# Joining layer 0 to layer 1: residual by TensorE, a two-step projection, values scaled by ScalarE, edge powers moved

## What was changed

The residual of the second half is added in PSUM by TensorE, as a product of the identity with `hn`, ahead of the projection; the projection of that half goes first with `ctx0` and then with the last chunk's part. VectorE's statistics and centring read that slot directly. The second statistics of half 0, and GpSimd's inverse deviation for them, move behind the scaling and the addition of chunk 14. `d1` goes to `acc`, so the values' slots hold no term of it, and the values of half 1 no longer wait for the maximum. Two groups of nine dummy products (identity with identity) are added on TensorE. ScalarE scales the values, block by block, where VectorE did it in one operation. Edge powers: before, chunk 0 ahead of the second transposed half, chunks 1 and 2 next, 3 to 7 behind the exponentials; now chunks 0 to 4 behind the scaled values, 5 and 6 behind `negative(0)`, 7 ahead of layer 2.

```diff
-EDGES_EARLY = 3
+EDGES_EARLY = 5
+WARM1 = 9
 # GpSimd, layer 0
-                if m in (O0_AT // 2 - 1, CHUNKS0 - 2):
+                if m == O0_AT // 2 - 1:
                     inverse_deviation(0)
...
+            inverse_deviation(0)
 # TensorE, end of layer 0
+                pe.wait_ge(S["biased"], 1)
+                pe.wait_ge(S["e0_done"], UNITS0 - 2)
+                late = range(T // 2, T)
+                for b in late:
+                    bs = slice(b * P, (b + 1) * P)
+                    mm(slot[0][:, bs], ident[:], hn[:, bs], start=(b == late[0]), stop=False)
                 values(CHUNKS0 - 1)
+                pe.wait_ge(S["ctx0_added"], CHUNKS0 - NH - 1)
+                for b in late:
+                    bs = slice(b * P, (b + 1) * P)
+                    mm(slot[0][:, bs], ctx0[:, bs], wT[:, WO, :], start=False, stop=False)
                 pe.wait_ge(S["ctx0_read"], CHUNKS0)
-                pe.wait_ge(S["ctx0_added"], CHUNKS0 - NH - 1)
-                for t in range(T // 2, T):
-                    bs, of_half = slice(t * P, (t + 1) * P), slice(t * P - HALF, (t + 1) * P - HALF)
-                    mm(slot[0][:, bs], ctx0[:, bs], wT[:, WO, :], start=True, stop=False)
+                for b in late:
+                    bs, of_half = slice(b * P, (b + 1) * P), slice(b * P - HALF, (b + 1) * P - HALF)
                     last = mm(slot[0][:, bs], part0[:, (CHUNKS0 - 1) % 2, of_half], wT[:, WO, :],
-                              start=False, stop=True)
+                              start=False, stop=(b == late[-1]))
 # TensorE, layer 1
-                    h_transposed(1, i, acc[:].rearrange("p i c -> p (i c)"))
+                    h_transposed(1, i, sums)
...
-                    project_T(1, slot[1], wa1[:, 1:2].broadcast_to((P, P)), i).then_inc(S["d1_psum"], 1)
+                    project_T(1, sums, wa1[:, 1:2].broadcast_to((P, P)), i).then_inc(S["d1_psum"], 1)
                     project_T(1, slot[2], wa1[:, 0:1].broadcast_to((P, P)), i).then_inc(S["s1_psum"], 1)
-                    if i == 0:
-                        pe.wait_ge(S["amax_row"], 1)
-                        mm(slot[0][:, 0:1], ones[0:1, :], amax[0:1, 1:2],
-                           start=True, stop=True).then_inc(S["amax_b"], 1)
-                        pe.wait_ge(S["adjf"], 1)
-                        pe.wait_ge(S["o0_read"], NH)
-                    else:
-                        pe.wait_ge(S["dmax1_ready"], 1)
+                    if i == 0:
+                        pe.wait_ge(S["o0_read"], NH)
+                    else:
+                        pe.wait_ge(S["adjf"], 1)
+                    last = values(i)
+                    if i == 0:
+                        pe.wait_ge(S["amax_row"], 1)
+                        mm(slot[1][:, 0:1], ones[0:1, :], amax[0:1, 1:2],
+                           start=True, stop=True).then_inc(S["amax_b"], 1)
+                        keep_clock(slot[1][:, HALF:HALF + P], WARM1)
                 last.then_inc(S["v1_psum"], 1)
+                keep_clock(acc[:, 0, 0:P], WARM1)
 # ScalarE, layer 1
-                edge_powers(range(1, EDGES_EARLY))
...
                 go(tB[:, HALF:N], tA[:, HALF:N], ACT.Exp, scale=-(1 - ALPHA)).then_inc(S["r1_ready"], 1)
-                edge_powers(range(EDGES_EARLY, T))
+                act.wait_ge(S["c1_ready"], 1)
+                for c in range(T):
+                    go(v1[:, c, 0:P], view[:, c, 0:P], ACT.Copy, scale=d1[:, c:c + 1]).then_inc(S["v1_ready"], 1)
+                act.wait_ge(S["beta_e"], 2)
+                act.wait_ge(S["adjf"], 1)
+                edge_powers(range(EDGES_EARLY))
...
                 negative(0)
+                edge_powers(range(EDGES_EARLY, T - 1))
                 h_transposed(2, [0], at=2)
                 negative(1)
...
             edge_masks(range(4, T))
-            act.wait_ge(S["beta_e"], 2)
-            act.wait_ge(S["adjf"], 1)
-            edge_powers(range(1))
             h_transposed(1, [1])
             layer1()
             stacked_keys(1)
+            edge_powers(range(T - 1, T))
             layer2()
 # VectorE, end of layer 0
                 scale(CHUNKS0 - 2)
+                norm_stats(0, xs)
                 scale(CHUNKS0 - 1)
                 norm_apply(0, hx, xs).then_inc(S["h_ready"], 1)
-                residual(1)
+                v.wait_ge(S["o0_psum"], 2)
+                norm_stats(1, slot[0])
+                centre(1, slot[0])
+                v.sem_inc(S["o0_read"], 1)
                 v.wait_ge(S["amax_tr"], 1)
...
-                norm_stats(1, tA)
-                centre(1)
                 scale_and_add(1)
                 norm_stats(1, xs)
 # VectorE, layer 1
-                v.sem_inc(S["dmax1_ready"], 1)
-                for i in range(2):
-                    cs = slice(i * HALF, (i + 1) * HALF)
+                shift(0)
                 v.wait_ge(S["v1_psum"], 1)
                 v.tensor_scalar(dm1, view[:, :, P], dmax1[:, 0:1], None, ALU.subtract).then_inc(S["dm1_ready"], 1)
+                shift(1)
                 v.wait_ge(S["c1_ready"], 1)
-                v.tensor_copy(v1[:, :, P], d1)
-                v.tensor_tensor(v1[:, :, 0:P], view[:, :, 0:P], spread(d1, P), ALU.mult)
+                v.tensor_copy(v1[:, :, P], d1).then_inc(S["z1_ready"], 1)
```

More of the change, by code:

```diff
@@ L582, in layer0 @@
                 last.then_inc(S["o0_psum"], 1)
             def layer1():
-                pe.wait_ge(S["amax_t"], 1)
-                nc.tensor.transpose(slot[0][0:1, 0:P], amax[:, 0:1], ident[:]).then_inc(S["amax_tr"], 1)
-                for i in range(2):
-                    h_transposed(1, i, acc[:].rearrange("p i c -> p (i c)"))
-                    if i == 0:
-                        pe.wait_ge(S["wa_ready"], 1)
-                    project_T(1, slot[1], wa1[:, 1:2].broadcast_to((P, P)), i).then_inc(S["d1_psum"], 1)
-                    project_T(1, slot[2], wa1[:, 0:1].broadcast_to((P, P)), i).then_inc(S["s1_psum"], 1)
-                    if i == 0:
-                        pe.wait_ge(S["amax_row"], 1)
-                        mm(slot[0][:, 0:1], ones[0:1, :], amax[0:1, 1:2],
-                           start=True, stop=True).then_inc(S["amax_b"], 1)
-                        pe.wait_ge(S["adjf"], 1)
-                        pe.wait_ge(S["o0_read"], NH)
-                    else:
-                        pe.wait_ge(S["dmax1_ready"], 1)
+                sums = acc[:].rearrange("p i c -> p (i c)")
@@ L604, in layer1, with values @@
+                def values(i):
                     for t in range(i * T // 2, (i + 1) * T // 2):
@@ L606, in layer1 @@
                                   start=True, stop=True)
+                    return last
+                for i in range(2):
+                    h_transposed(1, i, sums)
+                    if i == 0:
+                        pe.wait_ge(S["amax_t"], 1)
+                        nc.tensor.transpose(slot[1][0:1, 0:P], amax[:, 0:1], ident[:]).then_inc(S["amax_tr"], 1)
+                        pe.wait_ge(S["wa_ready"], 1)
+                    project_T(1, sums, wa1[:, 1:2].broadcast_to((P, P)), i).then_inc(S["d1_psum"], 1)
+                    project_T(1, slot[2], wa1[:, 0:1].broadcast_to((P, P)), i).then_inc(S["s1_psum"], 1)
+                    if i == 0:
[3 more added lines that the diff above has]
+                    last = values(i)
+                    if i == 0:
+                        pe.wait_ge(S["amax_row"], 1)
+                        mm(slot[1][:, 0:1], ones[0:1, :], amax[0:1, 1:2],
+                           start=True, stop=True).then_inc(S["amax_b"], 1)
+                        keep_clock(slot[1][:, HALF:HALF + P], WARM1)
                 last.then_inc(S["v1_psum"], 1)
+                keep_clock(acc[:, 0, 0:P], WARM1)
                 for i in range(2):
@@ L612, in layer1 @@
                         if i == 0:
+                            pe.wait_ge(S["z1_ready"], 1)
+                            pe.wait_ge(S["v1_ready"], c + 1)
                             pe.wait_ge(S["p1_ready"], c + 1)
@@ L890, in layer1 @@
                 go(tB[:, HALF:N], tA[:, HALF:N], ACT.Exp, scale=-(1 - ALPHA)).then_inc(S["r1_ready"], 1)
-                edge_powers(range(EDGES_EARLY, T))
+                view = psum[:, 0:2, :].rearrange("p s (k c) -> p (s k) c", c=256)
+                act.wait_ge(S["c1_ready"], 1)
[4 more added lines that the diff above has]
+                edge_powers(range(EDGES_EARLY))
                 def negative(i):
@@ L1157, in residual, with centre @@
                     v.wait_ge(S["o0_psum"], i + 1)
-                    link(v.tensor_tensor(tA[:, cs], slot[O0_AT % 3 if i == 0 else 0][:, cs], hn[:, cs], ALU.add))
+                    link(v.tensor_tensor(tA[:, cs], slot[O0_AT % 3][:, cs], hn[:, cs], ALU.add))
                     v.sem_inc(S["o0_read"], 1)
-                def centre(i):
+                def centre(i, src):
                     v.wait_ge(S["var_ready"], stats[0])
@@ L1165, in centre @@
```

(30 more changed lines are left out.)

## The program it belongs to

```python
# end of layer 0
out = ctx @ Wo.T + bo
out = out + h                                   # h = relu(layernorm(x))
out = layernorm(out) * gamma + beta
x = x + out
# layer 1
h  = maximum(layernorm(x), 0)
Wh = h @ W
e  = leaky_relu(Wh @ a[:D] + (Wh @ a[D:]).T, 0.2)
e  = where(adj > 0, e, -inf)
x  = x + elu(softmax(e) @ Wh)
# layer 3, the part that is prepared here
edge_power = (prior + 1e-6) ** softplus(beta_tilde)   # prior = adj, added to e as a log
```

## Baseline

| | before |
|---|---|
| time, median of 3 | 303.5 us |
| the profiled execution | 303.49 us, span 301.7 us |
| busy: TensorE, VectorE, ScalarE, GpSimd | 85%, 80%, 68%, 52% of the span |
| mean granted clock of TensorE, by core | 0.932 to 0.942 |
| last product of layer 0's values issued | 86.44 us, taking 1.06 us |
| first product of layer 1 with the values (L616) | 110.31 us |
| half the products of layer 1 done, all done | 119.83 us, 127.02 us |

### Profiler output for the unedited kernel

The page is one execution under the profiler, slowest core; times in us unless marked ns, Lnnn a source line. Parts: engine busy times, 40 slices in busy tenths (PEclk is TensorE's granted clock), DMA queues, the critical chain, the costliest instruction groups (busy, mean ns, idle before and its releaser), DMA issues.

```text
span 301.7 us, 5206 instructions; the slowest of 8 cores (299.6 to 301.7 us)
## 1 busy us (share of the span) xinstructions
PE 257.9 (85%) x2021; PEld 140.5 (47%) x2021; DVE 242.1 (80%) x431; ACT 204.1 (68%) x280; POOL 156.7 (52%) x96
## 2 busy tenths in 40 slices
PE   4979788999954859889799999999998499598885
PEld 4632121232222559847477777777765122122224
DVE  4487999889968388785899888888575999999953
ACT  1356767778676898155488787888413899879921
POOL 7462275947442500149999990000030379977950
PEclk9999999999999579999799999999999959777999
DMA  6995000000000010002430000000000000000001
GB/s 151 263 343 194 0 2 1 0 2 0 3 0 1 24 45 2 0 2 78 155 115 3 2 2 0 2 2 0 4 1 0 1 2 0 0 2 0 0 2 70
DMA packets 3912, 11.15 MB, mean 37 GB/s; under 512 B 688, under 2 KB 944, under 8 KB 3888
## 3 DMA queue, kind: packets, MB, share of 16 engines
q1 hardware_dynamic: 3600, 10.16, 10.7%
q10 hardware_dynamic: 288, 0.66, 0.9%
HBM read 10.29 MB, written 0.52 MB: 36 GB/s over the span
## 4 chain that ended last, share of the span: by engine, by line
PE 51%; DVE 10%; ACT 3%; issue 2%; POOL 0%; DVEq 0%; ACTq 0%; POOLq 0%
PE psum L443 11%; PE acc L766 8%; PE psum L628 7%; PE acc L648 6%; DVE ring L1382 3%; PE psum L616 3%; PE psum L459 3%; PE acc L616 2%; PE acc L759 2%; DVE tiles L1382 1%; PE psum L465 1%; PE psum L673 1%; PE psum L488 1%; PE psum L489 1%; PE psum L720 1%
## 5 line engine op out<-in xcount | busy, mean ns | idle before, releaser
L429 POOL TENSOR_TENSOR tiles<-tiles,edge 128x1024 f32<-128x1024 f32 x20 | 46.9, 2380 | 20.0 <-ACT tiles L971 20.0
L847 ACT ACTIVATE ring<-psum 128x1024 f32<-128x1024 f32 x32 | 31.2, 1023 | 18.0 <-PE psum L539 18.0
L345 POOL TENSOR_SCALAR rstd<-mv 128x4 f32<-128x4 f32 x10 | 2.5, 245 | 76.8 <-DVE mv L1040 76.8
L1280 DVE CUSTOM_DVE_ANT_0 ring<-psum,maskB 128x1024 f32<-128x1024 f32 x32 | 38.8, 1215 | 0.2 <-PE psum L628 0.2
L913 ACT ACTIVATE ring<-ring,small 128x1024 f32<-128x1024 f32 x32 | 36.7, 1146 | 2.9 <-DVE small L1280 2.9
L766 PE MATMUL acc<-tiles,v 128*32 128x512 f32 x128 | 34.0, 678 | 1.2 <-POOL tiles L429 1.2
L443 PE MATMUL psum<-ident,ring 128*128 128x128 f32 x256 | 33.9, 276 | 0.0
L395 POOL TENSOR_TENSOR xs<-xs,tC 128x512 f32<-128x512 f32 x13 | 20.1, 1548 | 26.2 <-DVE tC L1151 26.2
L443 PEld LDWEIGHTS psum<-ident,ring 128*128 128x128 f32 x256 | 29.9, 142 | 5.6 <-issue 1.5
L408 POOL TENSOR_SCALAR maskB<-v 128x1024 bf16<-128x1024 int32 x8 | 29.0, 3634 | 3.3 <-issue 1.3
L1382 DVE SCALAR_TENSOR_TENSOR ring<-psum,vn,edge 128x1024 f32<-128x1024 f32 x24 | 29.1, 1277 | 1.4 <-issue 0.7
(11 more groups left out here) (244 smaller groups left out, 647.6 us busy)
## 6 DMA issues: line engine op xcount, KB each, us to landing
edge<-in_adjT SPq DMA_DIRECT2D x8, 512.0 KB, 12.8
v<-in_adj SPq DMA_DIRECT2D x8, 512.0 KB, 4.0
rows<-in_rows ACTq DMA_DIRECT2D x1, 640.0 KB, 9.4
xin<-in_x SPq DMA_DIRECT2D x2, 256.0 KB, 3.0
out<-xs SPq DMA_DIRECT2D x2, 256.0 KB, 2.1
wT<-in_matrices SPq DMA_DIRECT2D x1, 320.0 KB, 13.4
wT<-in_matrices SPq DMA_DIRECT2D x1, 256.0 KB, 5.0
w<-in_L_gnn_W SPq DMA_DIRECT2D x2, 64.0 KB, 12.9
```

Of the source, the lines that this page charges most:

```text
L429: pool.tensor_tensor(tile, tile, edge[:, n % T, :], ALU.mult).then_inc(S["p3_pool"], 1)
L847: go(ring[:, u % RING, :], slot[slot0(u)], ACT.Exp, scale=SCALE).then_inc(S["e0_done"], 1)
L1280: v.tensor_tensor_reduce(out=ring[:, w % RING, :], in0=slot[1 - w % 2], in1=maskB[:, w // H0, :], scale=-SCALE, scalar=-FLOOR, op0=ALU.add ...
```

## A guess before measuring

Between layers a serial chain through VectorE, TensorE and ScalarE was taken to bound the kernel, then VectorE's tiles and TensorE's products. About 5.5 us gained (2.4, 1.9, 1.22) less 1.3 gives 4.2: 299.2 us, range 297.5 to 301.2.

## On the chip

New time over old: 0.9847, so faster.

The changed kernel takes 299.4 us (median of 4 runs, 298.78 to 300.03), the kernel before 303.56 us beside it: a ratio of 0.9847, 95% interval 0.9809 to 0.9886. It is faster by 4.2 us by the medians, by 4.6 us by the ratio.

The account below looks back on a forecast made before the run.

Parts of the forecast that it names:

- The end of layer 0: Before the norm of half 1: residual addition and half the projection leave the chain; statistics begin near 89.4 instead of 91.82, 2.4 us.
- The step that was too small: Ahead of half 1's statistics: they should begin right behind the norm of half 0, near 89.4 instead of 91.82 us.
- From that norm to the first product: Norm of half 1 to layer 1's first product: 1.9 us from TensorE's terms and values, 1.22 us from VectorE's scaling.
- clock and waits: TensorE's terms of half 1: 3.78 us, wait for the maximum included, should become about 2, values following at once; given 1.9 us.
- the scaling: Ahead of layer 1: VectorE's scaling of the values, 1.22 us, leaves the chain; ScalarE's eight small copies keep ahead of the tiles.
- The powers: ScalarE in layer 1: five edge powers, 2.4 us each, end near 117.5, delaying the first negative part 1.7 us; 1.3 lost.
- Layers 2 and 3 only shift: From layer 2 on: no gain or loss of their own; the last power fits 2.9 us of ScalarE idle time.
- The dummy products fill that gap: TensorE before half 1's terms: dummies fill the 3.4 us idle on the edge maximum, where the clock fell to 0.57, then 0.50.
- the strongest way to the other side: Whole kernel: dummies do not hold the clock and ScalarE's order delays half 0's work; 304.5 us; chance of slower 0.03.
- the dummies failing to hold the clock: TensorE ahead of layer 1: first part of the adverse case of 304.5 us, the dummy products not holding the clock.
- the half 0 norm and the stacked keys late by 4 to 5 us: Layer 1: second part of the adverse case of 304.5 us, this delay coming from ScalarE's order.

## Looking back

### Why the sum was right and its terms were not

The prediction was 299.2 us against 299.4 measured, a gain of 4.2 us forecast and 4.2 measured. That the sum came out was luck in part, as its terms were off by up to 0.8 us each, to both sides. The main cause is that the end of layer 0 is shorter: changed alone, on the kernel before, it brought the time from 304.26 to 300.67 us. With it put back alone, the kernel took 303.82 us against 304.07 before, nothing left. The dummy products come second: without them the changed kernel took 302.57 us. These numbers do not add up to the gain, since with the old, longer end the nine dummies ended 2.54 us before TensorE's next work and the clock fell; with eighteen it held at 1.00. Then the parts nearly add up. Averaged over the eight cores and the executions, the span was 300.9 us before, 297.6 with the new end of layer 0 alone, 299.3 with all the rest and eighteen dummies but the old end, and 296.2 with the whole change: 3.4 and 3.1 us for the end of layer 0, 1.7 and 1.3 us for the rest.

The terms, in order:

- **The end of layer 0, forecast at 2.4 us.** The last scaling came 0.5 us earlier, as said (4.62 to 4.09 us behind the last clip of the weights). From it to the norm of half 1 it took 11.1 us before and 8.7 us now on seven cores, so the whole is 2.9 us. The step that was too small took the norm of half 0 to stay where it was. It came 0.3 us earlier against the last clip (5.22 to 4.92 us), and not by the full 0.5, because it now begins as the inverse deviation from GpSimd arrives (87.69 and 87.72 us, core 0). The statistics behind it came 2.8 us earlier, and the stretch from them to the norm of half 1 shrank by another 0.1.
- **From that norm to the first product, forecast at 3.1 us (1.9 for clock and waits, 1.2 for the scaling).** It measured 3.1 us (11.6 to 8.5) against the slowest core of the kernel before, whose rows were used, and 2.4 us (10.9 to 8.5) against most cores, where the clock had risen again sooner. Both terms were off, and cancelled: with VectorE scaling as before the stretch is 9.0 us, so clock and waits gave 2.6 us on that core (2.0 on most), and the scaling 0.44, not 1.2, as VectorE waits 0.59 us there for an exponential in any case. The forecast had priced the two terms of half 1 alone, 3.78 to about 2 us, and read a wait for the maximum into the 3.78; there was none, it was the lower clock, and on that core the transposes (1.11 us, 0.66 now) and the values (1.76 us, 1.05 now) ran at it too.
- **The powers, forecast to give back 1.3 us.** They gave back 0.6: the stretch from the first product to layer 2 is 38.1 us, and 37.5 with ScalarE's copies gone, when the powers are done in time, as on the slowest core before. The first negative part was 1.14 us late (12.08 against 10.94 us behind the first product) and not 1.7, since ScalarE began the five powers 0.45 us behind the first product, not 0.8, and needed 11.6 us for them, not 11.9. On most cores of the kernel before that part was late already (11.4 to 11.8 us), and the stretch 37.9 to 38.3 us. Moving the scaling to ScalarE thus won 0.44 us and lost 0.6; with it undone the kernel took 299.13 us.
- **"Layers 2 and 3 only shift" failed.** The stretch up to layer 2 is about 5.3 us shorter (4.8 from 60.1 to 55.3, and 0.5 ahead of it), a microsecond more than forecast. But from the first exponential of layer 2 to the end the cores took 152.3 to 154.3 us before and 152.8 to 154.2 us after, 0.7 us more on average (152.9 to 153.6). Four cores ran the start of layer 2 at a granted clock of 0.73 to 0.84 (153.9 to 154.2 us to the end), where two of the kernel before had (153.9 and 154.3). The four cores without it took 153.2 us on average, six before 152.6; where these 0.6 us went is open.
- **"The dummy products fill that gap" held for the gap, not for every core.** Core 1 had the lower level ahead of the dummies, 0.60 between 92 and 96 us, in the terms of half 0. That lost it 1.7 us (10.4 instead of 8.7), through the broadcast of the edge maximum on TensorE, and it was the slowest core of the profiled execution.

So errors cancelled. Too little was forecast for the end of layer 0 (by 0.5 us) and for clock and waits (0.7), too much for what the powers take (0.7) and for the scaling (0.8). That leaves 1.1 us more gain up to layer 2 than forecast. About as much went again, unforeseen: 0.7 us on average from layer 2 on, and 1.7 us on the core that met the lower clock ahead of the dummies. Of the strongest way to the other side, the dummies failing to hold the clock occurred, but only with the old end of layer 0 (303.82 us); the half 0 norm and the stacked keys late by 4 to 5 us occurred in no run, as the stretch from the first product to layer 2 was 37.5 to 38.3 us in all of them.

What stays open: the traces up to layer 2 put the rest of the change at 2.4 us on top of the new end of layer 0 (57.7 to 55.3 on most cores), the average span at 1.3 us, and the times, 300.67 and 299.4 us beside different runs of the kernel before, with ratios of 0.9855 and 0.9847 whose intervals are half a per cent to each side, cannot tell them apart. Why one core meets the lower clock at 92 us and another at 144, in one execution of one program, no trace here shows.

### What to carry to other kernels

Here the dummy products held the clock when they lasted until the real work came (96.71 and 96.76 us), and nine of them did not when they ended 2.54 us before it. So read their end and the start of the next product in the trace, and size them anew whenever what TensorE waits for moves. Before an operation is moved off an engine, look at what that engine waits for right behind it (0.59 us of 1.22 was idle time anyway), and at what it pushes on the engine that receives it (a negative part late by 1.14 us). On eight cores the time is that of the slowest, so compare stretches from a fixed event on every core, since one core with a lower clock hides what the other seven gained.

### What was not expected of the hardware

In one execution of one program the cores differ in where the lower clock falls: core 1 at 0.60 between 92 and 96 us, cores 0, 4, 5 and 7 at 0.73 to 0.84 between 140 and 148 us, cores 2, 3 and 6 at neither, though all run the same instructions. A place where TensorE was half idle costs some cores nothing and others 1.3 to 1.5 us: with the old end of layer 0 and nine dummies, four of eight cores ran the projection at the lower level (0.50 to 0.70 between 88 and 92 us), with eighteen two of eight (0.50), and in the kernel before none. Yet TensorE was busy 2.1 to 2.2 of the 4 us ahead of it on every core of these three kernels whose clock was still at 1.00 there, those that then fell among them.
